# A graph layer and eight experts: the first normalization in two parts, and the experts' bias product stacked in fp32r

## The edit

In the first block the two first tiles go ahead of the three others through statistics, variance, root, inverse and normalization (`LEAD = 2`), with four semaphores in place of one; ScalarE takes a root of a dummy before its first copy. In the expert block, `b2` is loaded three times into rows 0, 32 and 64 of a zeroed tile of 72 rows; GpSimd rounds it to fp32r, and puts the rest (`b2` minus its rounded part) into the last 8 rows. The weights are stacked the same way along 72 columns, as high part, rest, high part. One transpose a node tile gives `wT` of 72 rows, in fp32r, and one fp32r matmul a tile makes all three passes at once.

```diff
@@ first block, VectorE
-                    for t in range(NT):
-                        nc.vector.bn_stats(ln_stats[:, t, :], x_sb[:, t, :]).then_inc(dve_done, 1)
-                    for t in range(NT):
-                        dve.wait_ge(dve_done, t + 1)
-                        nc.vector.bn_aggr(ln_mv[:, t, :], ln_stats[:, t, :]).then_inc(dve_done, 1)
-                    dve.wait_ge(dve_done, 2 * NT)
-                    nc.vector.tensor_scalar(ln_std[:], ln_mv[:, :, 1], EPS, None, ALU.add).then_inc(dve_done, 1)
-                    dve.wait_ge(std_ok, 1)
-                    nc.vector.reciprocal(ln_std[:], ln_std[:]).then_inc(dve_done, 1)
-                    dve.wait_ge(dve_done, 2 * NT + 2)
+                    def statistics(lo, up):
+                        for t in range(lo, up):
+                            nc.vector.bn_stats(ln_stats[:, t, :], x_sb[:, t, :]).then_inc(ln_counted, 1)
+                    def variance(lo, up):
+                        for t in range(lo, up):
+                            dve.wait_ge(ln_counted, t + 1)
+                            nc.vector.bn_aggr(ln_mv[:, t, :], ln_stats[:, t, :]).then_inc(ln_moments, 1)
+                        dve.wait_ge(ln_moments, up)
+                        nc.vector.tensor_scalar(ln_std[:, lo:up], ln_mv[:, lo:up, 1], EPS, None,
+                                                ALU.add).then_inc(eps_added, 1)
+                    def inverse(half, lo, up):
+                        dve.wait_ge(std_ok, half + 1)
+                        nc.vector.reciprocal(ln_std[:, lo:up], ln_std[:, lo:up]).then_inc(inverted, 1)
+                        dve.wait_ge(inverted, half + 1)
+
+                    statistics(0, LEAD)
+                    variance(0, LEAD)
+                    statistics(LEAD, NT)
...
-                    normalize(0)
-                    normalize(1)
+                    inverse(0, 0, LEAD)
+                    for t in range(LEAD):
+                        normalize(t)
+                    variance(LEAD, NT)
+                    x_lo(0)
                     dst_weights_lo(0)
-                    x_lo(0)
                     dst_weights_lo(1)
-                    for t in range(2, NT):
+                    inverse(1, LEAD, NT)
+                    for t in range(LEAD, NT):
                         normalize(t)
                         x_lo(t - 1)
@@ first block, ScalarE
+                    act.wait_ge(ident_ok, 1)
+                    nc.scalar.activation(warm[:], warm[:], ACT.Sqrt)
                     act.wait_ge(wab_in[0], 32)
                     nc.scalar.copy(w1ab_hl[0][:, 0], w1ab[:, 0]).then_inc(wab_hi, 1)
-                    act.wait_ge(dve_done, 2 * NT + 1)
-                    nc.scalar.activation(ln_std[:], ln_std[:], ACT.Sqrt).then_inc(std_ok, 1)
+                    def root(half, lo, up):
+                        act.wait_ge(eps_added, half + 1)
+                        nc.scalar.activation(ln_std[:, lo:up], ln_std[:, lo:up], ACT.Sqrt).then_inc(std_ok, 1)
+                    root(0, 0, LEAD)
                     for t in range(NT):
+                        if t == LEAD:
+                            root(1, LEAD, NT)
                         act.wait_ge(xT_psum, t + 1)
@@ expert block
-        b2_sb = sb(whole, "b2_sb", [NE, F])
-                    sp.dma_start(b2_sb[:], b2).then_inc(n_in, 16)
+            STACK = (0, 32, 64)
+            KS = STACK[2] + NE
+            w_hi = sb(s, "w_hi", [TP, NT, NE], F32R)
+            w_stack = sb(s, "w_stack", [TP, NT, KS])
+            wT = sb(s, "wT", [KS, NT, TP], F32R)
+            b2_raw = sb(s, "b2_raw", [KS, F])
+            b2_stack = sb(s, "b2_stack", [KS, F], F32R)
@@ SyncE, ahead of the loop over the experts' weights
+                    sp.wait_ge(b2_clear, 1)
+                    for r in STACK:
+                        sp.dma_start(b2_raw[r:r + NE, :], b2).then_inc(b2_in, 16)
@@ GpSimd, the two memsets first, the rest after its other work
+                    nc.gpsimd.memset(b2_raw[:], 0.0).then_inc(b2_clear, 1)
+                    nc.gpsimd.memset(w_stack[:], 0.0).then_inc(w_clear, 1)
...
+                    pool.wait_ge(b2_in, 16 * 3)
+                    nc.gpsimd.tensor_copy(b2_stack[:], b2_raw[:]).then_inc(b2_hi, 1)
+                    pool.wait_ge(b2_hi, 1)
+                    nc.gpsimd.tensor_tensor(b2_stack[STACK[2]:KS, :], b2_raw[STACK[2]:KS, :], b2_stack[STACK[2]:KS, :],
+                                            ALU.subtract).then_inc(b2_lo, 1)
+                    pool.wait_ge(b2_lo, 1)
+                    pool.wait_ge(weight_ok, 1)
+                    nc.gpsimd.tensor_copy(w_hi[:], weight[:]).then_inc(w_hi_ok, 1)
+                    pool.wait_ge(w_clear, 1)
+                    pool.wait_ge(w_hi_ok, 1)
+                    for r in (STACK[0], STACK[2]):
+                        nc.gpsimd.tensor_copy(w_stack[:, :, r:r + NE], w_hi[:]).then_inc(w_stacked, 1)
+                    nc.gpsimd.tensor_tensor(w_stack[:, :, STACK[1]:STACK[1] + NE], weight[:], w_hi[:],
+                                            ALU.subtract).then_inc(w_stacked, 1)
@@ TensorE
-                    pe.wait_ge(weight_ok, 1)
+                    pe.wait_ge(w_stacked, 3)
...
-                        last = nc.tensor.transpose(to, weight[:, t, :], ident[0:TP, 0:TP])
+                        last = nc.tensor.transpose(to, w_stack[:, t, :], ident[0:TP, 0:TP])
...
                     pe.wait_ge(wT_ok, 2)
+                    pe.wait_ge(b2_lo, 1)
...
-                        last = nc.tensor.matmul(bank, wT[:, t, :], b2_sb[:], start=True, stop=True)
+                        last = nc.tensor.matmul(bank, wT[:, t, :], b2_stack[:], start=True, stop=True)
```

More of the change, by code:

```diff
@@ L125, in gnn_moe @@
         with ExitStack() as s:
+            LEAD = 2
             rows = [sb(s, f"rows_{n}", [TP, NT, F2]) for n in ("dst", "src")]
@@ L140, in gnn_moe @@
             p_row = [ps(s, f"p_row{b}", [P, 512])[0:TP] for b in range(4)]
-            (x_in, b_in, w_in2, zeroed, ident_ok, dve_done, std_ok, xln_ok, xT_psum, xT_hi, xT_lo, wab_hi,
+            (x_in, b_in, w_in2, zeroed, ident_ok, ln_counted, ln_moments, eps_added, inverted, std_ok, xln_ok, xT_psum, xT_hi, xT_lo, wab_hi,
              wab_lo0, wab_lo, row_psum, dst_ok, src_ok, ids_clear, ids_float, ids_psum, ids_spread) = sems(
-                s, "x_in", "b_in", "w_in2", "zeroed", "ident_ok", "dve_done", "std_ok", "xln_ok",
+                s, "x_in", "b_in", "w_in2", "zeroed", "ident_ok", "ln_counted", "ln_moments", "eps_added", "inverted", "std_ok", "xln_ok",
                 "xT_psum", "xT_hi_s", "xT_lo_s", "wab_hi", "wab_lo0", "wab_lo", "row_psum", "dst_ok", "src_ok",
@@ L281, in _ @@
                     nc.scalar.copy(w2v_hl[0][:], w2raw[:, KF:C]).then_inc(w2_split, 1)
-                    act.wait_ge(ident_ok, 1)
                     nc.scalar.activation(warm[:], warm[:], ACT.Silu)
@@ L970, in gnn_moe @@
             rs1 = sb(s, "rs1", [TP, 8, NT])
-            wT = sb(s, "wT", [NE, NT, TP])
+            STACK = (0, 32, 64)
[5 more added lines that the diff above has]
+            b2_stack = sb(s, "b2_stack", [KS, F], F32R)
             b1e = [sb(s, f"b1e{b}", [P, KH]) for b in range(2)]
@@ L989, in gnn_moe @@
             p_log = p_a[0:TP, 0:NT * NE].rearrange("p (t e) -> p t e", t=NT)
-            (ids2_ok, chain2, aggT_psum, bn_done, var_ok, std3_ok, scale_ok, shift_ok, yT_ok, back_psum, joined, eps_ok, std4_ok, x1_ok, ln_done, xn_ok, xnT_psum, xnT_hi, xnT_lo, log_psum, log_ok, exp_ok, weight_ok, wT_psum, wT_ok,
+            (ids2_ok, chain2, aggT_psum, bn_done, var_ok, std3_ok, scale_ok, shift_ok, yT_ok, back_psum, joined, eps_ok, std4_ok, x1_ok, ln_done, xn_ok, xnT_psum, xnT_hi, xnT_lo, log_psum, log_ok, exp_ok, weight_ok, b2_clear, b2_in, b2_hi, b2_lo, w_clear, w_hi_ok, w_stacked, wT_psum, wT_ok,
              b1_psum, b1T_ok, b2_psum, b2_ok, pad_ok, h_psum, hid_ok, h_split, y_psum, y_added, out_in,
@@ L995, in gnn_moe @@
                 "ln_done", "xn_ok", "xnT_psum", "xnT_hi_s", "xnT_lo_s", "log_psum",
-                "log_ok", "exp_ok", "weight_ok", "wT_psum", "wT_ok", "b1_psum", "b1T_ok", "b2_psum",
+                "log_ok", "exp_ok", "weight_ok", "b2_clear", "b2_in", "b2_hi", "b2_lo", "w_clear", "w_hi_ok", "w_stacked", "wT_psum", "wT_ok", "b1_psum", "b1T_ok", "b2_psum",
                 "b2_ok", "pad_ok", "h_psum", "hid_ok", "h_split", "y_psum", "y_added", "out_in", "bias_ok",
@@ L1248, in _ @@
                     dve.wait_ge(ids2_ok, 1)
-                    dve.wait_ge(n_in, 16 * 5)
+                    dve.wait_ge(n_in, 16 * 4)
                     then(nc.vector.tensor_tensor(logit, p_log, over_nodes(gate_b[:, 0, :]), ALU.add))
@@ L1271, in _ @@
                     dve.wait_ge(wT_psum, 1)
-                    nc.vector.tensor_copy(wT[:, 0:4, :], p_a[0:NE, 0:4 * TP].rearrange(
+                    nc.vector.tensor_copy(wT[:, 0:4, :], p_a[0:KS, 0:4 * TP].rearrange(
                         "e (t n) -> e t n", t=4)).then_inc(wT_ok, 1)
```

(10 more changed lines are left out.)

## The program it belongs to

```python
def _layernorm(x, axis=-1, eps=1e-05):
    m = jnp.mean(x, axis=axis, keepdims=True)
    v = jnp.var(x, axis=axis, keepdims=True)
    return (x - m) / jnp.sqrt(v + eps)

# graph layer, on xn = _layernorm(x)
h = jnp.concatenate([x[dst], x[src], edge_attr], axis=1)
gate = sigmoid(_bn(silu(h @ W1f + b1f) @ W2f + b2f, g_int, beta_int))
msg = gate * (silu(h @ W1m + b1m) @ W2m + b2m)
agg = jax.ops.segment_sum(msg, dst, num_segments=N)
return relu(x + _bn(agg, g_bn, beta_bn))

# expert layer, on _layernorm of the sum; 8 experts, the top 2 weighted by a softmax
combine = (one_hot(topk_idx, 8) * topk_w[..., None]).sum(axis=1)
h = relu(einsum('td,edh->teh', x_flat, W1) + b1)
y = einsum('teh,ehd->ted', h, W2) + b2
out = einsum('ted,te->td', y, combine)
```

## Baseline

| | |
|---|---|
| time, median of 3 runs | 822.05 us (821.67 to 822.65) |
| time of the profiled execution | 818.59 us |
| its span | 816.8 us, granted TensorE clock 0.977 on the mean |
| PE busy | 778.4 us (95%) |
| DVE busy | 517.2 us (63%) |
| ACT busy | 454.9 us (56%) |
| POOL busy | 451.6 us (55%) |

### Its profile

One profiled execution on the slowest core, in us unless ns is written; L12 is line 12 of the kernel. 1 busy time (PEld: TensorE's weight loads), 2 busy tenths in 40 slices (PEclk: granted clock), 3 DMA queues, 4 the chain that ended last, 5 costly groups with the idle time before them and its releaser, 6 DMA issues. The chain is left out here.

```text
span 816.8 us, 14525 instructions
## 1 busy us (share of the span) xinstructions
PE 778.4 (95%) x4537; PEld 673.6 (82%) x4538; DVE 517.2 (63%) x891; ACT 454.9 (56%) x804; POOL 451.6 (55%) x381
## 2 busy tenths in 40 slices
PE   4889999999999999999999989999999995999998
PEld 3678888888888888888888868888888884999998
DVE  3357656566555656656556667778787886756564
ACT  2435455444555544555554477776767674857470
POOL 1577777777777777777777335545445463000000
PEclk9899999999999999999999989999999995999999
DMA  7789899999999999999999966665656543002101
GB/s 208 201 290 352 314 323 327 335 346 335 332 339 328 337 335 339 332 335 326 332 323 346 342 248 225 241 220 207 219 206 241 203 135 103 1 28 103 51 26 33
DMA packets 66431, 201.48 MB, mean 247 GB/s; under 512 B 9826, under 2 KB 17554, under 8 KB 66402
## 3 DMA queue, kind: packets, MB, share of 16 engines
q1 hardware_dynamic: 40266, 118.12, 40.4%
q0 software_dynamic: 25024, 81.94, 30.6%
q10 hardware_dynamic: 1112, 1.06, 0.5%
HBM read 155.93 MB, written 45.14 MB: 246 GB/s over the span
## 5 line engine op out<-in xcount | busy, mean ns | idle before, releaser
L120 POOL DMA_INDIRECT pre<-table_dst,idx x157 | 168.2, 1071 | 49.4 <-issue 47.5
L438 POOL DMA_INDIRECT from_src<-table_src,idx x157 | 164.8, 1050 | 47.8 <-issue 47.8
L359 POOL TENSOR_TENSOR hvT_lo<-hv,hvT_hi 128x1024 fp32r<-128x1024 f32 x40 | 99.2, 2481 | 111.1 <-ACT hvT_hi L354 111.1
L622 PE MATMUL p_h<-eaT_hi,w_hi 128*128 128x512 f32 (+1 forms) x320 | 136.0, 425 | 1.8 <-DVE eaT_lo L531 1.5
L622 PE MATMUL p_h<-eaT_lo,w_hi 128*128 128x512 f32 (+1 forms) x320 | 126.0, 394 | 0.0
L622 PE MATMUL p_h<-eaT_hi,w_lo 128*128 128x512 f32 (+1 forms) x320 | 125.9, 393 | 0.0
L555 DVE TENSOR_TENSOR pre<-pre,from_src 128x512 f32<-128x512 f32 (+1 forms) x157 | 99.8, 695 | 28.6 <-DMA from_src<-table_src,idx 28.5
L574 DVE TENSOR_TENSOR h_lo<-h_full,h_hi 128x512 fp32r<-128x512 f32 (+1 forms) x80 | 54.3, 681 | 97.0 <-ACT h_full L501 96.8
L633 PEld LDWEIGHTS p_h<-ident,pre 128*128 128x128 f32 x628 | 77.6, 140 | 22.7 <-DVE pre L555 1.9
L633 PE MATMUL p_h<-ident,pre 128*128 128x128 f32 x628 | 92.9, 272 | 1.3 <-DVE pre L555 1.1
L500 ACT ACTIVATE h_hi<-p_h 128x512 fp32r<-128x512 f32 (+1 forms) x78 | 45.8, 588 | 82.3 <-PE p_h L633 82.3
(11 more groups left out here) (226 smaller groups left out, 1695.8 us busy)
## 6 DMA issues: line engine op xcount, KB each, us to landing
h_val<-hv_st SPq DMA_DIRECT2D x40, 512.0 KB, 4.7
z_gate<-zg_st SPq DMA_DIRECT2D x40, 512.0 KB, 8.3
hv<-h_val SPq DMA_DIRECT2D x40, 512.0 KB, 4.4
gate<-z_gate SPq DMA_DIRECT2D x40, 512.0 KB, 3.4
ea<-in_edge_attr_dram SPq DMA_DIRECT2D x39, 512.0 KB, 8.0
raw<-in_L_ffn_W_dram SPq DMA_DIRECT2D x16, 512.0 KB, 4.7
pre<-table_dst,idx POOLq DMA_INDIRECT x157, 6.8
from_src<-table_src,idx POOLq DMA_INDIRECT x157, 5.4
```

The lines of the kernel that those rows point to most:

```text
L120: pool.indirect_dma_start(pre[b][0:n, t, :], None, table_dst, bass.IndirectOffsetOnAxis(ap=idx[b][0:n, t:t + 1], axis=0)).then_inc(got_dst ...
L359: nc.gpsimd.tensor_tensor(hvT_hl[b % 2][1][:], hv[b][:], hvT_hl[b % 2][0][:], ALU.subtract).then_inc(hv_lo, 1)
L438: pool.indirect_dma_start(from_src[b][0:n, t, :], None, table_src, bass.IndirectOffsetOnAxis(ap=idx[b][0:n, T + t:T + t + 1], axis=0)).the ...
L622: last = nc.tensor.matmul(p_h1[c][:, 0:w], w1_hl[wp][:, k, c * P:(c + 1) * P], eaT_hl[par][dp][:, k, 0:w], start=n == 0, stop=alone and n ...
```

## A guess before measuring

The prediction took TensorE to bound the edge loop (95% busy) and to stand alone in the chain at the end. It summed 1.1 + 1.75 + 1.5 = 4.35 us off 822.05 to 817.7, and predicted 817.8 us, range 815.8 to 820.3.

## Timing with the edit

The kernel now needs 0.86% less time.

| | before | after |
|---|---|---|
| first measurement, median | 821.86 us (819.6 to 822.65, 4 executions) | 814.91 us (812.61 to 815.84, 4 executions) |
| ratio, 95% interval | | 0.9914 (0.9889 to 0.9939) |
| the whole change measured again, median | 819.65 us (11 executions) | 815.17 us (6 executions) |
| ratio, 95% interval | | 0.9936 (0.9916 to 0.9956) |
| profiled execution: time, span | 818.59, 816.8 us | 812.61, 810.6 us |

The kernel became faster in both measurements: by 7.1 us (821.86 x 0.0086) in the first and by 5.2 us (819.65 x 0.0064) in the second, where the two medians themselves lie 4.5 us apart. Executions of one and the same kernel lie 6 us and more apart here (818.24 to 824.35 in 35 executions of the kernel before), and the experiments show part of where that comes from.

A forecast was written before the change was run, and what follows sets the result against it.

The forecast's parts named there:

- 4.35 us off 822.05: Whole kernel: savings of 1.1, 1.75 and 1.5 us taken off the time before, giving 817.7 us.
- The bias product's own time: Experts, near the end: five fp32r matmuls take 0.6 us instead of 2.34, so 1.75 us go.
- The clock behind it: Last product, after the bias products: no clock fall, two chances in three; 1.7 us less, of which 1.5 counted.
- The head: First normalization, near the start: first reciprocal 1.1 to 1.2 us sooner for the first two tiles; 1.1 us counted.
- Passing the head on: From the start through the edge loop: 1.1 us reaches the end, since TensorE bounds that loop (95% busy).
- The rival of the prediction: Last product: the clock falls anyway and stays low throughout, adding 3.9 us, so 823.1 us; slower was given 0.02.
- The stacking on GpSimd: Experts, near the end: it has 5 us between the weights and their transposes, so it costs nothing.

The follow-up runs named there:

- head alone: The kernel before with only the first block changed (two-part normalization, square root's table loaded first) and the old bias product; 819.6 us against 820.58, ratio 0.9986.
- tail alone: The kernel before with only the bias product changed (stacked in 72 rows, one fp32r matmul a tile) and the old first block; 816.51 us against 820.58, ratio 0.995.

## Review

### Why the prediction was right or wrong

The prediction was 817.8 us (its sum: 4.35 us off 822.05, 817.7), and its range ended at 815.8. Measured were 814.91 us and, in a second measurement, 815.17. The direction and the two mechanisms were right, and each term of the sum came out near its forecast where it acts; the level from which the sum was taken off, and the range around it, were not, and the time lay below the range.

**The main cause of the gain** is the bias product of the experts. Ten fp32 instructions with 8 rows, 2.34 us, became five fp32r matmuls with 72 rows, 0.58 us, and the clock of TensorE no longer falls behind them, so that the last product of 60 matmuls takes 7.26 us instead of 8.81. That is 3.3 us in the traces, in two of the changed kernel alike. With this half of the change alone the kernel took 816.51 us against 820.58, a ratio of 0.995 (0.9933 to 0.9967).

**The bias product's own time** was forecast at 1.75 us from the pace of the neighbouring fp32r matmuls (0.12 us each). Measured: 1.76. Right.

**The clock behind it** was the step with the most doubt: two chances in three, counted as 1.5 of 1.7 us. The 1.7 is 8.81 less 7.12 us, beside a granted clock of 0.55; that 1.5 of it would go was the author's estimate, which no run shows. Measured in its place: 1.55 in both traces of the change, 1.7 where the bias product was kept long and in fp32 but given 72 rows (7.12 us for the last product). The granted clock in the 2 us behind the old bias products was 0.55, behind the new ones 1.00. The forecast expected no fall with 72 rows and 0.6 us together, which the runs bear out, but it did not say whether the rows or the length matter: with five short fp32r matmuls of only 8 rows (0.78 us) the clock stays up too, and the kernel took 815.31 us beside 815.17. At the head of the kernel the pace shows a clock that rises while TensorE works: in all eight traces the matmuls of the table rows start 0.43 us apart at first and 0.23 apart after the first 6 to 12 of them. That a stretch of 8-row products lets it fall where the same stretch with 72 rows does not is shown by the run with 72 fp32 rows, in one trace and its time.

**The head** was forecast at 1.1 us, passed on whole because the edge loop behind it is bound by TensorE. Where it acts it gave more, 1.55 us between the traces before and after (from the first statistic to the first matmul of the table rows 4.38 instead of 5.93 us). The first reciprocal accounts for 1.28 us of it, forecast at 1.1 to 1.2. Loading the square root's table earlier brings 0.81 us of that by itself (10.48 to 9.67 us with that alone changed); the rest comes from the first two tiles, which no longer wait for the other three. With the head alone the kernel took 819.6 us against 820.58, ratio 0.9986 (0.9967 to 1.0006): 1.1 us, not told from zero or from 1.55. With only the square root's table loaded earlier it took 819.1 us, ratio 0.9979 (0.9965 to 0.9993). So what the two parts add to the table load is seen in the traces and not in the time. The load itself takes 1.28 us in every trace. In the kernel before, it starts 0.02 us behind the cast before it, and the root 0.02 us behind the load.

**Passing the head on** to the end was forecast because the edge loop is bound by TensorE. On the mean the 1.1 us may be right, but the loop does not begin so. In all eight traces TensorE stands idle for 0.9 to 2.2 us at 50 to 52 us, until VectorE has added up the first gathered rows, for which VectorE itself waits. In the kernel before that is 1.12 us and 6.20 us (start us, us, engine, line, work, [idle before <-releaser]):

```profile
50.11 2.58 DVE L555 TENSOR_TENSOR pre<-pre,from_src 128x512 f32<-128x512 f32 x4 [6.20 <-DMA from_src<-table_src,idx]
52.75 1.97 PE L633 MATMUL p_h<-ident,pre 128*128 128x128 f32 x16 [1.12 <-DVE pre L555]
```

A sooner first table row counts only as far as the gathered rows come sooner, and in single executions it did not arrive (the clock's first rise is the first entry of the trace's clock record):

| trace | first table row | clock first rises | first product of gathered rows | bias products start |
|---|---|---|---|---|
| before | 13.05 us | 16.7 us | 52.75 us | 802.70 us |
| head alone | 11.66 | 17.8 | 53.66 | 803.78 |
| bias product long in fp32, 72 rows, old head | 13.60 | 17.3 | 53.83 | 803.27 |
| whole change, second trace | 11.47 | 17.1 | 52.90 | 803.04 |
| whole change, 8 rows of the stack | 11.66 | 15.0 | 51.30 | 800.90 |
| whole change, first trace | 11.92 | 14.8 | 51.01 | 799.84 |

The two middle columns go with the last one (the clock's rise more closely than the gathered rows), the first does not. In the first five traces the bias products start 785.9 to 786.0 us behind the clock's first rise, whichever head they have, and in the sixth 785.0. Two more traces fall out, and both have further stretches of low clock: the tail alone (rise at 16.9, bias products at 805.03 us; low from 471 to 478 us) and the table load alone (14.8 and 803.24 us; low from 52 to 56 and from 472 to 476 us). That the moment of the rise is what drives the rest is not shown, only that the two move together; the same kernel had 14.8 and 17.1 us.

**The step that failed** is "4.35 us off 822.05", with 815.8 as the lower end: the level and the range, not the terms. Put in as the traces measured them, 1.55 + 1.76 + 1.55 = 4.86 us, the terms would have given 817.2 us, still inside the range. The 822.05 is the median of three executions, all at 821.67 us or more; 35 later executions of the same kernel have a median of 820.58 (818.24 to 824.35, only 8 of them at 821.67 or more), and the 11 beside the second measurement 819.65. Taken off that last level the forecast sum gives 815.3 us, and 815.17 was measured beside it. The page of the profile before had a warning, an execution at 818.59 us. The range reached 2 us down from the forecast. Four executions against four, as first measured, alone carry an error of the ratio of 0.0025 to either side, 2 us, which left nothing for the level. It fits that the first measurement gave 7.1 us, the second 5.2, and the two halves together 5.2 (1.1 and 4.1). Why those first executions of the kernel before took so long stays open: three of three at 821.67 us or more would be rare, about 1 in 80, if they came from the spread of the 35 (an estimate, (8/35) cubed), so a slower chip is not excluded, although the changed kernel was no slower there (814.91 and 815.17 us). That one kernel, profiled twice, came to its bias products 3.2 us apart shows how large the scatter between two executions is.

**The rival of the prediction**, a clock that falls anyway and stays low for the whole last product (823.1 us), did not come: in the three traces with the old bias product the last product took 8.81, 8.82 and 8.81 us, in the five with other ones 7.09 to 7.32. In the kernel before 18 matmuls were slow (805.20 to 808.58 us, about 0.21 us apart instead of 0.12), as the rival assumed.

**The stacking on GpSimd** was forecast to cost nothing. In the kernel after it is done at 710.64 us, and TensorE transposes the stacks at 715.14:

```profile
709.51 0.34 POOL L1081 CAST w_hi<-weight 125x40 fp32r<-125x40 f32 x1 [10.30 <-DVE weight L1310]
709.99 0.42 POOL L1085 COPY w_stack<-w_hi 125x40 f32<-125x40 f32 x2
710.38 0.26 POOL L1086 TENSOR_TENSOR w_stack<-weight,w_hi 125x40 f32<-125x40 f32 x1
```

4.5 us are left between them. Right.

### What to carry to other kernels

Small products in plain fp32 with few rows can cost more than their own time when they stand between large ones, here 1.7 us on top of 2.34: look at the granted clock right behind them, and try making them short in fp32r or filling the rows; here each of the two kept the clock up (7.32 and 7.12 us for the product behind them instead of 8.81). A function table that ScalarE will need can be loaded while it waits for its first data; here that took 0.8 us out of the head. And where the clock rises and falls at several places of a kernel, three executions do not fix its level to better than 1 or 2 us (here 822.05 us, where 35 gave 820.58 and 11 gave 819.65): take the range of a forecast from that, compare a change with executions measured beside it, and profile one kernel twice before explaining a difference of 2 us between two traces.

### What the runs showed of the hardware

A normalization of 125x256 on VectorE took 0.40 to 0.41 us where it did not meet GpSimd's cast of the edge numbers, and 0.62 to 1.20 us in the four traces where one met it. With the table load alone moved:

```profile
L218 DVE TENSOR_SCALAR xln<-x_sb,ln_mv,ln_std x5: 402/406/1196, 9.9 to 16.1; 125x256 f32<-125x256 f32 x5
```

In the kernel after:

```profile
L230 DVE TENSOR_SCALAR xln<-x_sb,ln_mv,ln_std x5: 402/407/412, 9.8 to 15.9; 125x256 f32<-125x256 f32 x5
```

The three numbers are the shortest, the median and the longest in ns: 1196 ns beside a cast at 10.25 to 11.28 us, at most 412 where the cast came after the first two tiles (10.91). The kernel before had a longest of 639. In the four traces where a normalization met the cast it ended 0.15 us behind the cast's end, whenever it had begun (before: 10.71 to 11.35 us beside a cast until 11.19). So the two parts also moved the first normalizations out of the cast's way, which the prediction did not see.

The low clock behind the 8-row products (PEclk 0.50) lasted 3.4 us (from about 805.2 to 808.6 us) in the kernel before and cost 1.7 us; nothing on TensorE stood still before it. It began 0.1 to 0.2 us behind the last bias product in two traces and 1.1 us behind it in the one with the table load alone, with the same cost (8.81 us).
